# A fourth f16 bank in each batch of a DCT kernel, its low half made behind the statistics, and an earlier chain

### Which function is being tuned?

```python
# x: (16, 256, 128, 128) float32
def _gn(v, G=32, eps=1e-5):            # normalised over 8 channels x 128 x 128
    g = v.reshape(B_, G, C_ // G, H_, W_)
    m = jnp.mean(g, axis=(2, 3, 4), keepdims=True)
    s = jnp.var(g, axis=(2, 3, 4), keepdims=True)
    return ((g - m) / jnp.sqrt(s + eps)).reshape(v.shape)
...
y = jnp.einsum('bchw,vw->bchv', x, Wx)      # Wx, Wy: 128x128 DCT matrices
out = jnp.einsum('bchv,kh->bckv', y, Wy)
...
x = x + _L0_conv_ref(_gn(x))
```

### What does the change do?

Before, places 3, 5 and 7 of a batch (from the fifth batch on, 61 batches) had their first bank of stage 1 in f16; now places 1, 3, 5 and 7 do. In VectorE's step the low half of x comes behind the statistics instead of ahead of them. The chain of a batch starts nine groups ahead of it instead of seven, and the statistics run 16 groups ahead instead of 15; the table for the start is extended to match.

```diff
-               13: (27, 28), 14: (28, 30), 15: (30, 31), 16: (31, 32)}
+               13: (27, 28), 14: (28, 30), 15: (30, 32), 16: (32, 33)}
...
-CHAIN_AHEAD = 7
-STATS_AHEAD = CHAIN_AHEAD + BATCH
+CHAIN_AHEAD = 9
+STATS_AHEAD = CHAIN_AHEAD + BATCH - 1
 SINGLE_LOADS = 4
-HALVED_PLACES = (3, 5, 7)
+HALVED_PLACES = (1, 3, 5, 7)
...
                 chain_at(g, 0)
                 if inside(g - RESIDUAL_LAG):
                     residual(g - RESIDUAL_LAG)
-                if x_split_at(g) is not None:
-                    low_of_x(x_split_at(g))
                 chain_at(g, 1)
                 for ahead in range(*FIRST_STATS.get(g, (g + STATS_AHEAD, g + STATS_AHEAD + 1))):
                     if inside(ahead):
                         group_stats(ahead)
+                if x_split_at(g) is not None:
+                    low_of_x(x_split_at(g))
                 chain_at(g, 2)
```

### What did one profiled run look like?

The page is one execution under the profiler, slowest core; times in us unless marked ns, Lnnn a source line. Parts: engine busy times, 40 slices in busy tenths (PEclk is TensorE's granted clock), DMA queues, the critical chain, the costliest instruction groups (busy, mean ns, idle before and its releaser), DMA issues.

```text
span 1626.7 us, 54211 instructions
## 1 busy us (share of the span) xinstructions
PE 1600.3 (98%) x21350; PEld 1591.7 (98%) x21350; DVE 1564.1 (96%) x2827; ACT 1309.8 (81%) x2297; POOL 1335.0 (82%) x1518
## 2 busy tenths in 40 slices
PE   7899999999999999999999999999999999999998
PEld 6899999999999999999999999999999999999997
DVE  7899999999999999999999999999999999999995
ACT  4588888888888888888888888878888888888886
POOL 3578888888888888888888888888888888888886
PEclk8999999999999999999999999999999999999999
DMA  9999999999999999999999999999999999999966
GB/s 280 367 352 341 342 344 340 342 333 340 339 344 345 335 340 340 345 338 344 334 342 341 348 336 332 341 351 336 338 337 340 343 341 338 337 338 350 335 201 183
DMA packets 667084, 540.43 MB, mean 332 GB/s; under 512 B 8272, under 2 KB 536784, under 8 KB 666832
## 3 DMA queue, kind: packets, MB, share of 16 engines
q10 hardware_dynamic: 528416, 268.45, 56.4%
q1 hardware_dynamic: 138416, 268.52, 48.9%
HBM read 268.50 MB, written 268.44 MB: 330 GB/s over the span
## 4 chain that ended last, share of the span: by engine, by line
PE 95%; DVE 3%; DMA 1%; issue 1%; ACT 0%; SPq 0%; POOL 0%; DVEq 0%; POOLq 0%; ACTq 0%
PE t_ps L507 46%; PE y_ps L520 14%; PE y_ps L522 14%; PE y_ps L523 14%; PE t_ps L504 3%; PE t_ps L503 3%; PE t_ps L502 3%; DVE part_stats L246 1%; DVE x_ring L336 1%; DMA x_ring<-x_dram 1%; SPq L224 0%; POOL tl L450 0%; ACT th L388 0%; ACT t_sb L388 0%; PE chain_ps L538 0%
## 5 line engine op out<-in xcount | busy, mean ns | idle before, releaser
L450 POOL TENSOR_TENSOR tl<-t_sb,th 128x1024 f16<-128x1024 f32 x512 | 1093.5, 2136 | 255.4 <-ACT t_sb L388 154.3
L507 PE MATMUL t_ps<-dct,x_ring 128*128 128x128 f32 x6728 | 868.5, 280 | 12.2 <-ACT t_sb L388 6.3
L507 PEld LDWEIGHTS t_ps<-dct,x_ring 128*128 128x128 f32 x6728 | 796.7, 193 | 13.2 <-ACT t_sb L388 7.4
L388 ACT ACTIVATE th<-t_ps,inverse 128x512 f16<-128x512 f32 x841 | 581.8, 692 | 176.4 <-PE t_ps L507 149.4
L520 PE MATMUL y_ps<-dh,th 128*128 128x128 f16 x4096 | 712.0, 219 | 2.2 <-POOL tl L450 1.1
L523 PE MATMUL y_ps<-dh,tl 128*128 128x128 f16 x4096 | 712.2, 219 | 0.0
L522 PE MATMUL y_ps<-dl,th 128*128 128x128 f16 x4096 | 712.1, 219 | 0.0
L336 DVE SCALAR_TENSOR_TENSOR x_ring<-y_ps,undo,x_ring 128x1024 f32<-128x1024 f32 x513 | 651.7, 1270 | 12.6 <-PE y_ps L523 12.4
L246 DVE BATCH_NORM_STATS2 part_stats<-x_ring 128x6 f32<-128x512 f32 x1024 | 652.1, 679 | 4.7 <-DMA x_ring<-x_dram 4.7
L388 ACT ACTIVATE t_sb<-t_ps,inverse 128x512 f32<-128x512 f32 x841 | 584.6, 695 | 0.0
L520 PEld LDWEIGHTS y_ps<-dh,th 128*128 128x128 f16 x4096 | 401.5, 98 | 4.5 <-POOL tl L450 1.9
(11 more groups left out here) (40 smaller groups left out, 575.2 us busy)
## 6 DMA issues: line engine op xcount, KB each, us to landing
out_dram<-x_ring ACTq DMA_DIRECT2D x255, 1024.0 KB, 10.4
x_ring<-x_dram SPq DMA_DIRECT2D x254, 0.5 KB, 9.9
x_ring<-x_dram SPq DMA_DIRECT2D x4, 512.0 KB, 6.5
out_dram<-x_ring ACTq DMA_DIRECT2D x1, 512.0 KB, 5.7
out_dram<-x_ring ACTq DMA_DIRECT2D x2, 256.0 KB, 5.1
dct<-dct_dram SPq DMA_DIRECT2D x1, 64.0 KB, 1.8
```

Of the source, the lines that this page charges most:

```text
L388: last = nc.scalar.activation(into, t, ACT.Identity, scale=gain)
L450: nc.gpsimd.tensor_tensor(tl[:, g % SPLIT_RING, :], t_sb[:, g % T_RING, :], th[:, g % SPLIT_RING, :], ALU.subtract).then_inc(tl_done, 1)
L507: last = nc.tensor.matmul(into, x_ring[:, s, i * P:(i + 1) * P], dct[:, :], start=first, stop=True, skip_group_check=True)
```

### What were the times without the change?

| | before |
|---|---|
| median of three runs | 1627.97 us (1627.94 to 1629.01) |
| the profiled execution's own time | 1628.53 us |
| its span in the profile | 1626.7 us |
| TensorE (PE) busy | 1600.3 us, 98% |
| VectorE (DVE) busy | 1564.1 us, 96% |
| ScalarE (ACT) busy | 1309.8 us, 81% |
| GpSimd (POOL) busy | 1335.0 us, 82% |
| low half of x, L318 | 183 times, 174.4 us, mean 953 ns |
| TensorE's idle time before L507 / L520 | 12.2 us / 2.2 us |
| VectorE's idle time before the residual, L336 | 12.6 us, mostly for TensorE's y_ps |
| chain of waits, by engine | PE 95%, DVE 3%, DMA 1%, issue 1% |

### What was expected?

VectorE was to bound the kernel, with TensorE waiting for it: a batch of 24.83 - 0.64 + 0.67 = 24.86 us gave about 1630 us, and 10 us of waiting left was said to give 1638 us, range 1619 to 1660.

### What happened to the run time?

Change in run time: +13.3%.

The changed kernel takes 1847.48 us (median of four runs, 1841.24 to 1849.26) against 1628.49 us for the kernel before beside it: ratio 1.1335, 95% interval 1.1322 to 1.1349. The forecast was 1638 us.

A forecast was written before the change was run, and what follows sets the result against it.

The forecast's parts named there:

- the direction: Whole kernel: slower by over 0.2% given 0.56, within 0.2% 0.22, faster by over 0.2% 0.22.
- the wait for GpSimd: VectorE's low half and GpSimd's subtraction want the same path to SBUF; mean low half 0.21 us above the shortest before.
- Each new f16 bank gives TensorE 0.25 us back: TensorE stage 1: f16 bank 0.67 us against fp32 0.92; 61 banks give 15 us, alone ending at about 1613 us.
- 24.83 - 0.64 + 0.67 = 24.86 us: VectorE's batch: 24.83 before, minus 0.64 of low-half waits, plus 0.67 for one more low half; kernel about 1630 us.
- I take 0.04 us of waiting left per low half: Low half behind the statistics catches GpSimd's gap in most batches; waiting left 0.16 us a batch, 10 us in all.
- The chain nine groups ahead ... removes no work: On VectorE, the early chain puts its steps into groups without a low half, evening the load but removing no work.
- The last sum: Whole kernel: about 1630 us without low-half waits, plus 10 us of waiting left, given as 1638 us.
- The other side I named: VectorE's waits vanish, even load takes slack near the ends, TensorE sets more of the end: about 1619 us; faster 0.22.

### Why was the prediction wrong?

The prediction was 1638 us (1619 to 1660) and the kernel took 1847.48 us. It had the direction right and named the wait for GpSimd, and it had the size of that wait wrong by far.

The main cause of the outcome is that VectorE's low half of x, which reads x and its high half from SBUF, stands still inside the instruction until GpSimd's subtraction ends. Its mean went from 953 to 1576 ns. What that is worth shows best with the low half put back ahead of the statistics and all else of the change kept: the kernel took 1643.78 us, 204 us less, and its low halves 189.4 us in all instead of 384.5, 195 us less. That the wait is for the second input was tried by replacing only that instruction by one of as many elements with one input: in the same place, with four f16 banks, the kernel took 1626.98 us and no such instruction over 678 ns, though 148 of the 244 started inside a subtraction. The replacement is another operation (a maximum over an axis of length one), has no scalar operand and writes a rounded copy of x, so it is a probe and not a repair. The residual rules out that these other differences matter: it is the operation of the low half, with a scalar operand too, but with one of its two tensors in PSUM, and of 513 in the kernel before 481 started inside a subtraction and none took over 1.29 us. The Trainium skill has this rule in "SBUF — State Buffer", section "Who interferes with whom": a VectorE instruction with two inputs in SBUF contends with a GpSimd instruction that reads SBUF, while one with at most one SBUF input (outside the two-port modes) does not. The traces of this case agree on both counts, 1.94 us for the low half that started inside a subtraction and 0.67 us for the one-input instruction that also did.

Step by step:

- "Each new f16 bank gives TensorE 0.25 us back": nothing in the runs speaks against it. It could not reach the end because VectorE became the slower engine, as forecast. Even with the one-input instruction, which never waits for GpSimd, VectorE's batch took 24.82 us, against 24.83 before, and the kernel 1626.98 us and not 1613. The page of that run still puts 91% of the chain on TensorE, but the gaps between its matmul starts add up to 12 us more than in the kernel before. The added ones are mostly 0.2 to 0.3 us, and the record of the fp32 matmul ahead of them lasts 281 ns, so little of them shows as idle time.
- Without any wait for GpSimd's subtraction, I put VectorE's batch at 24.83 - 0.64 + 0.67 = 24.86 us: too low by 0.21 us. With four banks and the low half ahead of the statistics, where hardly any low half collides, the batch took 25.07 us and the kernel 1643.78 us. In that batch the four low halves took 2.63 us and the rest 22.44 us; in the batch read in the kernel before, three low halves took 2.53 us and the rest 22.30 us. So the rest grew by 0.14 us, a term the sum left out: the chain's first step now stands right behind the statistics that it reads and waits for them, 1.43 us from those statistics to the next residual instead of 1.28 us. The other 0.07 us is mainly that the waits in that batch were shorter than the mean of the run.
- "I take 0.04 us of waiting left per low half": this is the step that failed. In the changed kernel a low half lasts 1576 ns in the mean, 0.84 us above the shortest of 732 ns, 21 times what I took. I had placed the new position against GpSimd's subtractions in the trace of the kernel before, where TensorE sets the pace and VectorE follows it. There the place is indeed good: moved alone, with three banks, it brought the low half to 765 ns at an unchanged 1628.95 us. With the fourth bank the subtractions lie elsewhere against VectorE's steps, and good and bad change places. In the old place 125 of 183 low halves started inside a subtraction with three banks and 9 of 244 with four; in the new place 66 of 183 with three (65 with the chain nine groups ahead as well), nearly all of them in its last 0.2 us, and 181 of 244 with four. I had also forecast that VectorE would become the slowest engine. Once it leads, the other engines wait for it, and a gap read while TensorE leads need not be there any more: the two forecasts did not go together. That it is the lead that shifts the subtractions, and nothing else that the fourth bank brings, is how I read these runs; no run changes the lead alone.
- "The chain nine groups ahead ... removes no work": true, but it adds some, the 0.14 us a batch of above. With three banks and the new place that did not reach the end (1628.8 us), for TensorE led. The program does not allow the fourth bank with the chain seven ahead, for the low half of place 1 would then be due before the batch's scale exists in VectorE's own order; so the fourth bank was not run without it.
- The last sum is off by itself: 1630 us and 10 us of waiting give 1640 and not 1638 us. It changes nothing in the outcome.
- The other side I named was a faster kernel, about 1619 us: it did not come, even without the collision.

Neither part of the change does it alone: the fourth bank with the old place costs 0.9%, the new place with three banks nothing, both together 13%. The chain nine groups ahead is in both runs with four banks. What keeps the subtraction on the low half once VectorE leads is settled only in part. TensorE's wait for the low half is not it: made a group earlier, that wait fell from 139.0 to 0.0 us and the kernel took 1858.63 us. ScalarE's wait for the residual ahead of each store has to do with about a third of the loss: with the store two groups later the kernel took 1778.26 us. ScalarE also waits for VectorE's chain before each root (214.0 us in the changed kernel, 116.9 before), and TensorE for the residual (13.7 us); these were not tried, and stay open.

### What carries over to other kernels?

Where a VectorE instruction reads two tensors from SBUF beside a busy GpSimd, its length depends on when it starts: read its minimum, median and maximum beside its mean, and compare each start with GpSimd's timeline. Do not take it that a place found free in a trace stays free when the change hands the pace to another engine: count the instruction with its full wait in the bad case, here up to 1.9 us (the longest low half of all runs took 2.61 us, the shortest of its run 0.73), and widen the range accordingly. An engine that the page shows 97% busy may be standing still inside its instructions: of VectorE's 1777 us here, about 206 are such waits.

### What did the runs show of the hardware?

- The wait lasts to the end of the GpSimd instruction, and at most the first 0.19 us of the low half's own 0.74 is done before: low halves that started at 810.00, 817.09 and 824.75 ended 0.55 us, 0.55 us and 0.54 us after the subtraction in their way had ended (811.62, 818.48, 825.74), against 0.74 us for a free one from start to end. Of the 181 that started inside a subtraction none ended less than 0.54 us after it.
- It goes both ways, and the one that starts second waits: a GpSimd instruction of one partition by eight elements took 0.20 us alone and 0.65 us where a low half was running, and the subtraction that started at 803.63, 0.25 us into a low half, took 2.48 us instead of 2.13, while that low half kept its 0.74 us.
- VectorE's residual, with one input in PSUM and one in SBUF, took 1270 ns in the mean in the kernel before, where 481 of 513 started inside a subtraction, and 1273 ns in the changed one, where 140 did; none took over 1286 ns. It doesn't wait for the subtraction.
- A wait taken away at one place can come back at another. With the low half made a group earlier, TensorE's 139 us ahead of the f16 banks were gone, 108 us came up ahead of its fp32 banks and its second stage, and the kernel was 11 us slower. With the store later, ScalarE's wait ahead of the copies of an f16 bank was 188 us less and that ahead of an fp32 bank 118 us more, and the kernel was 69 us faster.
